# A graph network on one core: VectorE's 16-bit comparisons in two parts, and the node features reloaded from ScalarE's queue

## The chip, the cores and the metric

The kernel runs on one core of a Trainium2 chip. The metric is the device time of one execution in microseconds (us), as the median of several runs. Engines go by their profile names: PE is TensorE (PEld its weight loads), DVE VectorE, ACT ScalarE, POOL GpSimd, SP SyncE; a "q" behind a name means the engine's DMA queue.

## What is computed

Two graph layers over 6250 nodes of 128 features and 206250 edges. Cut to what matters:

```python
edge_index = stack([src, dst])            # 206250 edges, sorted by dst
h = relu(layernorm(x))
x = x + gcn(h, edge_index)                # layer 0: h W_lin W_gcn, weighted by degrees,
                                          # summed over edges into dst, + b, layernorm, relu
h = relu(layernorm(x))                    # layer 1: attention with 4 heads
q = h Wq + bq;  k = edge_attr_128 Wk + bk;  v = edge_attr_128_n2 Wv + bv
score = <q[src], k> / sqrt(32)            # softmax over the edges with one src
x = x + segment_sum(softmax(score) * v, src) Wo + bo
```

Layer 0 sums over the edges by `dst`, for which the edges come in order. Layer 1 groups them by `src`, for which they don't, so the kernel sorts the two rows of attributes of every edge by `src`.

## The kernel before, in words

Nodes are handled in tiles of 128, of which there are 49 (50 with padding, `NT`), edges in 202 *steps* (`STEPS`) of 8 columns (`STREAMS`) of 128. One program per engine runs through five stages in order, without a barrier between them; semaphores alone order the work.

*Front:* constants, loads, and counts of edges per group of 32 source nodes.

*Edge stage* (`scatter_stage`). Two things run side by side. First the sorting: in each of 202 rank steps VectorE compares the keys of 8 columns with a ruler (`tile_hots`, line 396, 1568 elements of 16 bits into one of three buffers `among`), TensorE ranks them (line 940), VectorE multiplies and ScalarE sums (lines 786 to 794, 694) to the row of the table `table_s` to which each edge's attributes go. SyncE loads these attributes into a ring of three steps (`load_rows`, line 590, and `load_numbers`, line 579), and GpSimd sends them off, in 8 indirect DMAs a step (`scatter_rows`, line 615). GpSimd may lag behind the ranks: it makes 114 of the 202 steps in this stage, 114 to 135 in the node stage and the rest in layer 1 (`POOL_STEPS`). SyncE loads the rows of a step when those of three steps before have been sent.

Second, layer 0. From rank step 16 on come 101 batches of degree comparisons (line 849: one of 2048 elements, `hot_p`, and one of 800, `hot_t`). Rank step 44 gives `starts` (line 872). From step 47 to step 200 there are 196 batches of edges, each with two comparisons on VectorE (line 904 with 2048 elements and line 907 with 1568), 16 matmuls (line 1026) whose results ScalarE copies out (line 733), and for every fourth batch the sums of a node tile on TensorE (line 1045), which VectorE adds up (line 913). The keys of the edges come by 25 gathers (line 766), which stand in GpSimd's program between the scatters, the first behind step 31 after `starts`. From the fourth on, each waits until TensorE has used the batch that was three before it. `tile_summed` counts node tiles.

The comparisons of edges lie in memory of the node features `x` (`xres`), which are overwritten and loaded again at the end of the stage.

*Node stage* (`nodes_stage`): VectorE normalizes layer 0's sums in 5 batches of 10 tiles and adds the reloaded features (line 1324, the 17th us of the stage). TensorE, ScalarE and VectorE make from each tile the query matrices G (lines 1341, 1383), and ScalarE stores them. GpSimd meanwhile sends steps 114 to 135.

*Layer 1* begins when SyncE has seen the first 136 steps sent (`FIRST_STEPS`), all G stored and x stored (line 1582 and after). It runs 400 units of TensorE work. GpSimd's remaining steps are paced by these units. The *output* follows.

Before the change SyncE's program in the node stage waits for the last tile's sum, issues the two DMAs of the reload (line 1281), and then goes on with the rows of steps 117 to 138. ScalarE's program has in the same place, behind a wait that has long been met, three small multiplications for biases.

Of the kernel before, what the change touches and what calls it, by code (L numbers as in the profile page):

```python
# [24 lines left out]
ALU = mybir.AluOpType  # L25
# [3 lines left out]
P = 128  # L29
# [8 lines left out]
TILES = -(-N // P)  # L38
NT = TILES + TILES % 2
SN = P // HEADS  # L40
PARTS = P // SN
STILES = -(-N // SN)
# [27 lines left out]
HC = 16  # L70
# [5 lines left out]
STREAMS = 8  # L76
# [10 lines left out]
GW = TILES * GN  # L87
# [37 lines left out]
AMONG = 3  # L125
BATCH_T, GSTS = 10, 4
ROWS_EVERY = 23 / 8
AHEAD = {"l1_summed": 2}
FUSED = 1
assert USED <= COLS and COLS % (2 * SC) == 0 and COLS % HC == 0 and HOT_STEPS == 2 * NT + 1 and PAD_KEY // P >= TILES  # L130
assert TILES < KW and 4 * GW <= 512 and GROUPS_T % HC == 0 and HOTS_K % 2 == 0 and 2 * KW_NODES >= 8 + 7 and N // 8 * 8 <= N < P * P
assert (STEPS - POOL_STEPS[1]) * ROWS_EVERY <= STILES and STILES % 2 == 0 and GW % 2 == 0
X_OVERWRITTEN = -(-3 * COLS // D)
# [12 lines left out]
def need(eng, sem, count):  # L146

    if not isinstance(count, int) or count > 0:
        eng.wait_ge(sem, count)
# [67 lines left out]
def in_pairs(ap, n):  # L217

    return ap.rearrange("p c (a w) -> p c a w", a=1).to_broadcast([P, ap.shape[1], n // 2, 2])


def node_tiles(ap):
    return ap.rearrange("(t p) d -> p t d", p=P)
# [169 lines left out]

def tile_hots(m, dve, i):

    dve.tensor_tensor(m["among"][i % AMONG].rearrange("p (s t w) -> p s t w", s=STREAMS, w=2),
                      m["ruler"][:, :].rearrange("p (a t w) -> p a t w", a=1, w=2).to_broadcast([P, STREAMS, STILES // 2, 2]),
                      in_pairs(m["keys_t"][:, i, :, :], STILES), ALU.is_equal).then_inc(m["hot_ready"], 1)


def part_base(m, dve, c, part):
# [217 lines left out]
def scatter_stage(nc, m):  # L619
# [32 lines left out]
    def key_event(b):  # L652
        return b + (0 if b == 0 else QUADS * (HOTS_K * b - HOTS_K // 2))
# [33 lines left out]
    def scalar(act):  # L687
        def sums(i):

            for h in range(2):  # L690
                act.wait_ge(m["selected"], 2 * i + h + 1)
                for k in range(STREAMS // 2 - h * FUSED):
                    at = m["products"][:, h, k, :]
# [75 lines left out]
    def vector(dve):  # L769
        c = Chain(dve, m["dve_chain"], m["chain_at"])  # L770
# [72 lines left out]
        def degree_hots(j):  # L843
            k = j % 2
            need(dve, m["deg_summed"], j - 1)
            if j == 0:
                dve.wait_ge(m["planes_stored"], 32)
            for hot_n, which, n in ((m["hot_p"], 0, P), (m["hot_t"], 1, NT)):
                last = dve.tensor_tensor(hot_n[:, k, :, :].rearrange("p c (n w) -> p c n w", w=2),  # L849
                                         m["iota_l"][:, 0:n].rearrange("p (a n w) -> p a n w", a=1, w=2).to_broadcast([P, HC, n // 2, 2]),  # L850
                                         in_pairs(m["of_node"][which][:, j * HC:(j + 1) * HC, :], n), ALU.is_equal)
            last.then_inc(m["deg_hot"], 1)

        def starts(i):
# [43 lines left out]
        def edge_hots(j):  # L898
            k, b, at = j % 2, j // HOTS_K, j % HOTS_K * HC
            dve.wait_ge(m["group_read"], key_event(b) + 1)  # L900
            if j > 1:
                dve.wait_ge(m["group_summed"], quad_event(j - 2, QUADS - 1) + 1)
            keys = m["edge_keys"][:, b % 2, :, :]
            dve.tensor_tensor(m["hot_l"][:, k, :, :].rearrange("p c (n w) -> p c n w", w=2),  # L904
                              m["iota_l"][:, :].rearrange("p (a n w) -> p a n w", a=1, w=2).to_broadcast([P, HC, P // 2, 2]),
                              in_pairs(keys[:, at:at + HC, :], P), ALU.is_equal)
            last = dve.tensor_tensor(m["hot_w"][:, k, :, :].rearrange("p c (n w) -> p c n w", w=2), m["ruler_w"][:, :, :].rearrange("p c (n w) -> p c n w", w=2),
                                     in_pairs(keys[:, P + at:P + at + HC, :], GW), ALU.is_equal)
            last.then_inc(m["hots_ready"], 1)

        def add_up(t):
# [355 lines left out]
def nodes_stage(nc, m):  # L1267
# [3 lines left out]
    def part(b):  # L1271
        return slice(b * BATCH_T, (b + 1) * BATCH_T)
# [3 lines left out]
            scatter_rows(m, pool, i, None)  # L1276

    def sync(sp):
        sp.wait_ge(m["tile_summed"], TILES)
        for k, (first, end) in enumerate(((0, BATCH_T), (BATCH_T, X_OVERWRITTEN))):  # L1280
            sp.dma_start(m["xres"][:, first:end, :], node_tiles(m["x"][first * P:end * P, :])).then_inc(m["x_again_loaded"][k], 16)
        for i in range(POOL_STEPS[0] + KRING, POOL_STEPS[1] + KRING):
            load_rows(m, sp, i, m["rows_loaded"])
            load_numbers(m, sp, i)
# [78 lines left out]
    def scalar(act):  # L1363
        def root(b, which):
            act.wait_ge(m["sqrt_asked"], 2 + 2 * b + which)
            nc.scalar.activation(m["std"][:, part(b)], m["var"][:, part(b)], ACT.Sqrt).then_inc(m["sqrt_done"], 1)

        def hidden(t):
            if t % BATCH_T == 0:
                act.wait_ge(m["norm_ready"], 3 + 2 * (t // BATCH_T))  # L1370
            need(act, m["h2_transposed"], t - 1)
            nc.scalar.activation(m["hs"][:, t % 2, :], m["work"][:, t, :], ACT.Relu, scale=m["rstd"][:, t:t + 1]).then_inc(m["h2_ready"], 1)

        def turned(t):
            act.wait_ge(m["h2_transposed"], t + 1)
            need(act, m["q_summed"], t - 1)
            nc.scalar.copy(m["hT"][:, t % 2, :], m["bank"][t % 2][:, 0:P]).then_inc(m["h2T_ready"], 1)

        def taken(t):
            u, v = t % 2, t % GSTS  # L1380
            act.wait_ge(m["G_summed"], t + 1)
            need(act, m["G_stored"][v], t // GSTS * 16)
            nc.scalar.copy(m["gst"][:, v, :, :].rearrange("d q n -> d (q n)"), m["bank"][4 + u][:, :]).then_inc(m["G_ready"], 1)

        def queries(t):
            u = t % 2
            act.wait_ge(m["q_summed"], t + 1)
            need(act, m["G_summed"], t - 1)
            for h in range(HEADS):
                last = nc.scalar.activation(m["qm"][:, u, :, h, :], m["bank"][2 + u][:, 0:P].rearrange("d (q n) -> d q n", q=PARTS), ACT.Identity,  # L1390
                                            scale=m["qscale"][:, h:h + 1], bias=m["query_bias"][:, h:h + 1])
            last.then_inc(m["q_ready"][u], 1)

        def stored(t):
            act.wait_ge(m["G_ready"], t + 1)
            act.dma_start(m["G_dram"][t * PARTS * P:(t + 1) * PARTS * P, :].rearrange("(q d) n -> d q n", q=PARTS),
                          m["gst"][:, t % GSTS, :, :]).then_inc(m["G_stored"][t % GSTS], 16)
        def residual(b):

            act.wait_ge(m["x_ready"], b + 1)  # L1400
            act.dma_start(node_tiles(m["x_dram"])[:, part(b), :], m["xres"][:, part(b), :]).then_inc(m["x_stored"], 16)
        for u in range(KRING):
            act.wait_ge(m["rows_loaded"][u], 48 * (SHIFT_STEPS // KRING + 1))
        nc.scalar.mul(m["query_bias"][:, :], m["qscale"][:, :], m["w"]["bq"][:, 0:1])
        nc.scalar.mul(m["key_bias"][:, :], m["qscale"][:, :], m["w"]["bk"][:, 0:1])
        nc.scalar.mul(m["hT"][:, 1, :].rearrange("d (h n) -> d h n", h=HEADS), column(m["qscale"][:, :], [P, HEADS, SN]), m["w"]["bk"][:, 0:1])
        act.wait_ge(m["w_transposed"], 2)
        nc.scalar.copy(m["hT"][:, 0, :], m["bank"][7][:, 0:P]).then_inc(m["wT_ready"], 1)
        act.wait_ge(m["w12_summed"], 2)
        nc.scalar.copy(m["bias_q"][:, :], m["bank"][7][:, P:P + HEADS])  # L1410
        nc.scalar.copy(m["bias_c"][:, :], m["bank"][7][:, P + HEADS:P + HEADS + 1]).then_inc(m["w12_ready"], 1)
        act.wait_ge(m["w12_ready"], 2)
        for which in range(2):
            root(0, which)
        hidden(0)
        hidden(1)
        turned(0)
        hidden(2)
        turned(1)
        for t in range(NT):  # L1420
            b, stage = t // BATCH_T + 1, t % BATCH_T
            if b < NT // BATCH_T and stage in (2, 6):
                root(b, stage // 4)
            if t + 3 < NT:
                hidden(t + 3)
            if t + 2 < NT:
                turned(t + 2)
            if t % 2 == 0:
                queries(t + 1)
            if t > 0:  # L1430
                stored(t - 1)
            if t % BATCH_T == 2:
                residual(t // BATCH_T)
            taken(t)
        stored(NT - 1)
# [831 lines left out]
```

## Time and profile before

| | |
|---|---|
| median of 3 timed runs | 3205.29 us (3205.01 to 3205.69) |
| span of the profiled execution | 3957.7 us |
| PE, DVE, ACT, POOL busy in it | 2767.7, 2395.6, 1877.8, 1943.5 us |
| edge stage, to the last tile's sum | up to 2205.8 us |
| node stage, to the first load of layer 1 | 2205.8 to 2469.3 us |
| layer 1 and output | 2469.3 to 3957.7 us |

The profile's execution is 752 us longer than the timed ones. What lies around its span isn't told by it. Busy time is that of an engine's own instructions; a wait is charged to what ended it. "Another core or an unknown queue", or "remote", is a wait for whose end the profile finds no instruction near it in time. The program runs on one core.

### The profile page before, as it was taken

Reading aid. Unit: us, or ns where it says so; the run is one execution under the profiler, and the core shown is the slowest. Engines: PE = TensorE matmul, PEld = TensorE weight load, DVE = VectorE, ACT = ScalarE, POOL = GpSimd, SP = SyncE. Lnnn points to the kernel's source line nnn. Section 1 sums busy time; section 2 is a strip of 40 time slices with the busy share of each in tenths; the row PEclk is TensorE's granted clock in tenths of the full one; section 3 lists DMA queues with packets and bytes.
Section 4 is the critical chain, followed back from the end, with each engine's and each line's share of the span. In section 5 each row is a group of like instructions: output and inputs, shape, how many; then the busy total and the mean of one; then the engine's idle time right before and its main releaser. Section 6 shows DMA issues by size and latency. Waiting matters only on the chain.

```text
span 3957.7 us, 63127 instructions
## 1 busy us (share of the span) xinstructions
PE 2767.7 (70%) x20446; PEld 1988.9 (50%) x20446; DVE 2395.6 (61%) x4644; ACT 1877.8 (47%) x6123; POOL 1943.5 (49%) x1876
## 2 busy tenths in 40 slices
PE   3343566374756647565608572999999999999998
PEld 2112343142433324343305340777877777788888
DVE  7575688264745646565409880455555555688887
ACT  0232347263645546455408451455554455566664
POOL 5786606635444354454660475577777777100000
PEclk8555667687888878787859775999999999999999
DMA  3655513534343343433550596999999999777771
GB/s 118 197 163 157 154 34 98 172 92 140 102 132 110 100 136 109 125 120 106 160 158 1 175 282 206 316 342 347 357 341 339 339 345 341 232 222 222 222 222 58
DMA packets 551829, 751.11 MB, mean 190 GB/s; under 512 B 192202, under 2 KB 427806, under 8 KB 551498
## 3 DMA queue, kind: packets, MB, share of 16 engines
q1 hardware_dynamic: 422458, 439.00, 37.4%
q0 software_dynamic: 96160, 291.60, 19.9%
q10 hardware_dynamic: 32880, 16.39, 1.4%
q8 instruction: 172, 2.82, 0.3%
q14 instruction: 159, 1.30, 0.1%
HBM read 500.16 MB, written 246.06 MB: 189 GB/s over the span
## 4 chain that ended last, share of the span: by engine, by line
PE 54%; another core or an unknown queue 16%; DVE 10%; issue 9%; ACT 9%; DMA 0%; DVEq 0%; SPq 0%; ACTq 0%
PE bank L1622 10%; PE bank L1649 9%; PE bank L1045 9%; PE bank L1631 5%; PE bank L1026 5%; PE bank L1640 4%; PE bank L940 4%; ACT row_base L694 3%; ACT work L733 3%; PE bank L1616 2%; DVE parts L849 2%; PE bank L1997 1%; PE bank L987 1%; DVE qm L1341 1%
## 5 line engine op out<-in xcount | busy, mean ns | idle before, releaser
L615 POOL DMA_INDIRECT table_s<-ring,place x1612 | 1753.0, 1087 | 833.4 <-issue 452.1
L733 ACT CAST work<-bank 128x392 bf16<-128x392 f32 x784 | 361.3, 498 | 753.4 <-remote 508.2
L1026 PE MATMUL bank<-xres 128*128 128x98 bf16 x3136 | 263.8, 219 | 645.7 <-issue 320.5
L694 ACT ACTIVATE row_base<-row_base 128x196 f32<-128x196 f32 x1414 | 495.8, 355 | 195.0 <-DVE row_base L786 147.9
L786 DVE TENSOR_TENSOR row_base<-bank,among_all 128x784 f32<-128x784 f32 x202 | 196.1, 971 | 621.3 <-remote 346.2
L1026 PEld LDWEIGHTS bank<-xres 128*128 128x128 bf16 x3136 | 182.6, 103 | 737.3 <-issue 339.9
L1045 PE MATMUL bank<-parts,work 128*128 128x384 bf16 x2401 | 503.2, 368 | 0.0
L1684 ACT COPY exT<-bank 128x384 f32<-128x384 f32 x596 | 268.6, 483 | 452.9 <-PE bank L1640 219.9
L1622 PE MATMUL bank<-kT,G 128*128 128x512 f32 (+2 forms) x1192 | 477.1, 509 | 3.0 <-ACT kT L1677 2.5
L1649 PE MATMUL bank<-kv_rows,exT 128*128 128x129 f32 x3576 | 476.0, 279 | 0.5 <-issue 0.2
L1725 DVE TENSOR_REDUCE gmax<-bank 128x1 f32<-128x384 f32 (+1 forms) x400 | 301.1, 753 | 235.5 <-PE bank L1622 155.8
L1649 PEld LDWEIGHTS bank<-kv_rows,exT 128*128 128x128 f32 x3576 | 440.8, 195 | 1.4 <-issue 0.9
L1677 ACT COPY kT<-bank 128x384 f32<-128x384 f32 x596 | 275.4, 485 | 174.8 <-PE bank L1631 169.0
L1045 PEld LDWEIGHTS bank<-parts,work 128*128 128x128 bf16 x2401 | 254.4, 109 | 183.4 <-issue 79.1
L1631 PE MATMUL bank<-ident,kv_rows 128*128 128x128 f32 x1788 | 300.6, 281 | 51.7 <-ACT exT L1684 26.8
L766 POOL DMA_INDIRECT key_rows<-table_k,starts x25 | 26.9, 1076 | 581.5 <-PE bank L1026 472.8
L1102 DVE SCALAR_TENSOR_TENSOR place<-kv_rows,iota_h 128x768 bf16<-128x768 f32 (+1 forms) x392 | 295.9, 755 | 16.3 <-DMA kv_rows<-table_s 15.6
L1693 ACT ACTIVATE ex<-bank,shift 128x384 f32<-128x384 f32 (+1 forms) x400 | 292.9, 732 | 0.0
L1631 PEld LDWEIGHTS bank<-ident,kv_rows 128*128 128x128 f32 x1788 | 212.6, 142 | 158.3 <-issue 81.6
L904 DVE TENSOR_TENSOR xres<-iota_l,edge_keys 128x2048 bf16<-128x2048 f16 x196 | 238.9, 1219 | 86.6 <-remote 55.3
L940 PE MATMUL bank<-among_all,not_before 128*128 128x392 bf16 x808 | 201.4, 372 | 110.8 <-DVE row_base L786 68.8
L694 ACT ACTIVATION_READ_ACCUMULATOR row_base<-row_base 128x1 f32 x1414 | 268.0, 190 | 0.0
(299 smaller groups left out, 4088.9 us busy)
## 6 DMA issues: line engine op xcount, KB each, us to landing
kv_rows<-table_s SPq DMA_DIRECT2D x196, 816.0 KB
ring<-in_kv SPq DMA_DIRECT2D x278, 512.0 KB
kv_rows<-table_s SPq DMA_DIRECT2D x204, 408.0 KB, 4.0
ring<-in_kv POOLq DMA_DIRECT2D x124, 512.0 KB
table_s<-ring,place POOLq DMA_INDIRECT x1612
G<-G_dram SPq DMA_DIRECT2D x400, 64.0 KB
G_dram<-gst ACTq DMA_DIRECT2D x50, 256.0 KB
x_dram<-xres ACTq DMA_DIRECT2D x5, 640.0 KB
```

Of the source, the lines that this page charges most:

```text
L615: pool.indirect_dma_start(out=m["table_s"], out_offset=bass.IndirectOffsetOnAxis(ap=m["place"][0:n, i, k:k + 1], axis=0), in_=m["ring"][0: ...
L694: last = nc.scalar.activation(at, at, ACT.Identity, accum_out=m["place_f"][:, i % 2, h * STREAMS // 2 + k:h * STREAMS // 2 + k + 1])
L733: nc.scalar.copy(m["blocks"][:, t % 2, :, at:at + 4 * GN].rearrange("p h (g w) -> p g h w", w=GN), m["bank"][4 + e % 2][:, 0:4 * GW].rearr ...
L940: return pe.matmul(m["banks"][:, b, 0:LANES_BANK], weights[:, :], m["among"][i % AMONG][:, b * LANES_BANK:(b + 1) * LANES_BANK], start=Fal ...
L1026: last = pe.matmul(m["bank"][4 + e % 2][:, g * GW:(g + 1) * GW], m["hot_l"][:, k, x * 4 + g, :], m["hot_w"][:, k, x * 4 + g, :], start=(g ...
L1045: last = pe.matmul(out, m["blocks"][:, t % 2, h, :], m["parts"][:, h, :, :].rearrange("p k d -> p (k d)"), start=False, stop=(h == TILES - 1))
L1102: return dve.scalar_tensor_tensor(out=out, in0=keys.to_broadcast(shape), scalar=first_node, in1=iota.to_broadcast(shape), op0=ALU.subtract ...
L1622: last = pe.matmul(out[:, first:end], m["G"][:, ring(n, GSLOTS), :], keys[:, first:end], start=False, stop=True, skip_group_check=True)
L1631: last = pe.transpose(turned[e % TURNS][:, j * P:(j + 1) * P], m["kv_rows"][:, slot(n) + h, j, 0:D], m["ident"][:, :])
L1649: last = pe.matmul(out, m["exT"][:, of, j * P:(j + 1) * P], m["kv_rows"][:, slot(n) + h, j, D:D + VW], start=(h == 0 and j == 0), stop=(h ...
L1693: nc.scalar.activation(m["ex"][:, :, :].rearrange("p h e -> p (h e)")[:, of * SGE:(of + wide) * SGE], of_scores(n), ACT.Exp, bias=m["shift ...
L1725: dve.tensor_reduce(gmax, of_scores(n), AX_X, ALU.max).then_inc(m["reduced"], 1)
```

## The change

Each long 16-bit comparison of VectorE is issued as two, each over half of the columns (`HOT_PARTS = 2`): lines 396, 904, 907 and the long form of 849. The short form of 849 stays whole. The semaphore is raised by the last of them. The order on VectorE stays, except that 904's and 907's halves alternate. And the two DMAs of the reload, with the wait for the last tile's sum, move from SyncE's program to ScalarE's, ahead of its first wait in the node stage.

```diff
+HOT_PARTS = 2
 def tile_hots(m, dve, i):
-    dve.tensor_tensor(m["among"][i % AMONG].rearrange("p (s t w) -> p s t w", s=STREAMS, w=2),
-                      m["ruler"][:, :].rearrange("p (a t w) -> p a t w", a=1, w=2).to_broadcast([P, STREAMS, STILES // 2, 2]),
-                      in_pairs(m["keys_t"][:, i, :, :], STILES), ALU.is_equal).then_inc(m["hot_ready"], 1)
+    n = STREAMS // HOT_PARTS
+    for k in range(0, STREAMS, n):
+        last = dve.tensor_tensor(m["among"][i % AMONG].rearrange("p (s t w) -> p s t w", s=STREAMS, w=2)[:, k:k + n, :, :],
+                                 m["ruler"][:, :].rearrange("p (a t w) -> p a t w", a=1, w=2).to_broadcast([P, n, STILES // 2, 2]),
+                                 in_pairs(m["keys_t"][:, i, k:k + n, :], STILES), ALU.is_equal)
+    last.then_inc(m["hot_ready"], 1)
...
-            for hot_n, which, n in ((m["hot_p"], 0, P), (m["hot_t"], 1, NT)):
-                last = dve.tensor_tensor(hot_n[:, k, :, :].rearrange("p c (n w) -> p c n w", w=2),
+            for hot_n, which, n, parts in ((m["hot_p"], 0, P, HOT_PARTS), (m["hot_t"], 1, NT, 1)):
+                for x in range(0, HC, HC // parts):
+                    last = dve.tensor_tensor(hot_n[:, k, x:x + HC // parts, :].rearrange("p c (n w) -> p c n w", w=2),
...
+            n = HC // HOT_PARTS
+            for x in range(0, HC, n):
+                dve.tensor_tensor(m["hot_l"][:, k, x:x + n, :].rearrange("p c (n w) -> p c n w", w=2),
...
+                last = dve.tensor_tensor(m["hot_w"][:, k, x:x + n, :].rearrange("p c (n w) -> p c n w", w=2),
...
     def sync(sp):
-        sp.wait_ge(m["tile_summed"], TILES)
-        for k, (first, end) in enumerate(((0, BATCH_T), (BATCH_T, X_OVERWRITTEN))):
-            sp.dma_start(m["xres"][:, first:end, :], node_tiles(m["x"][first * P:end * P, :])).then_inc(m["x_again_loaded"][k], 16)
         for i in range(POOL_STEPS[0] + KRING, POOL_STEPS[1] + KRING):
...
+        act.wait_ge(m["tile_summed"], TILES)
+        for k, (first, end) in enumerate(((0, BATCH_T), (BATCH_T, X_OVERWRITTEN))):
+            act.dma_start(m["xres"][:, first:end, :], node_tiles(m["x"][first * P:end * P, :])).then_inc(m["x_again_loaded"][k], 16)
         for u in range(KRING):
             act.wait_ge(m["rows_loaded"][u], 48 * (SHIFT_STEPS // KRING + 1))
```

## Rows read from the trace of the kernel before

**Rows 1.** The page: its header, and the chain that ended last, by engine.

```profile
span 3957.7 us, 63127 instructions
...
PE 54%; another core or an unknown queue 16%; DVE 10%; issue 9%; ACT 9%; DMA 0%; DVEq 0%; SPq 0%; ACTq 0%
```

**Rows 2.** The chain in order of time (start, length, what), its longest piece.

```profile
1979.58 65.40 another core or an unknown queue
```

**Rows 3.** Stretches: from:to, length, busy us and count by engine, granted clock, DMA.

```profile
core 0: us, PE busy (x) PEld busy (x) DVE busy (x) ACT busy (x) POOL busy (x), PEclk, DMA share, GB/s
82.80:500.00 417.20, 164.58 (x1365) 92.24 (x1363) 271.84 (x446) 114.00 (x570) 292.48 (x252) 0.58 0.56 169
500.00:633.00 133.00, 88.81 (x829) 52.34 (x829) 118.03 (x190) 67.95 (x307) 21.88 (x12) 0.67 0.07 21
2469.30:3463.00 993.70, 941.59 (x6912) 773.84 (x6913) 520.09 (x1078) 506.90 (x1041) 649.37 (x704) 0.98 0.93 330
3463.00:3957.70 494.70, 483.11 (x3810) 420.49 (x3808) 403.32 (x1288) 304.32 (x806) 0.00 (x0) 0.99 0.66 189
```

**Rows 4.** Groups by line in 2091.5 to 2191.2: one 786 each rank step.

```profile
L786 DVE TENSOR_TENSOR row_base<-bank,among_all 128x784 f32<-128x784 f32 x17 | 16.5, 970 | 9.5 <-PE bank L940 5.9 <-ACT row_base L694 3.5
```

**Rows 5.** Timeline (start, length, engine, line) around the node stage; idle time in brackets.

```profile
2205.80 1.36 SPq L1281 DMA_DIRECT2D xres<-in_x  x2
...
2221.84 1.69 POOL L615 DMA_INDIRECT table_s<-ring,place  x1 [159.48 <-DMA ring<-sources]
...
2222.73 1.49 DVE L1324 SCALAR_TENSOR_TENSOR xres<-work,xres 128x1280 f32<-128x1280 f32 x1
...
2235.72 0.41 DVE L1341 TENSOR_SCALAR qm<-bank,w_bq,qscale 128x128 f32<-128x128 f32 x1
...
2366.19 0.41 DVE L1341 TENSOR_SCALAR qm<-bank,w_bq,qscale 128x128 f32<-128x128 f32 x1 [5.08 <-PE bank L1447]
...
2437.69 0.97 POOL L615 DMA_INDIRECT table_s<-ring,place  x1 [0.30 <-issue]
```

**Rows 6.** The scatters alone (line 615) in two stretches of the node stage.

```profile
2222.00:2367.00 145.00, 116.05 (x96) 0.71 0.89 267
...
2377.90:2449.00 71.10, 54.19 (x56) 0.50 0.78 239
```

**Rows 7.** All scatters: least, median, longest in ns, first and last start.

```profile
L615 POOL DMA_INDIRECT table_s<-ring,place x1612: 905/969/4776, 87.6 to 3386.8; - x180
```

**Rows 8.** GpSimd's waits: for what, us in total, times, longest.

```profile
POOL key_rows L766 <- PE bank L1026: 472.8, 21, 31.0
...
POOL key_rows L766 <- DVE starts L872: 107.9, 1, 107.9
```

**Rows 9.** Timeline, scatters beside VectorE's instructions in the edge stage.

```profile
1957.01 0.97 POOL L615 DMA_INDIRECT table_s<-ring,place  x1 [0.30 <-issue]
1957.03 0.97 DVE L786 TENSOR_TENSOR row_base<-bank,among_all 128x784 f32<-128x784 f32 x1 [11.37 <-remote]
...
1960.19 1.22 DVE L904 TENSOR_TENSOR xres<-iota_l,edge_keys 128x2048 bf16<-128x2048 f16 x1
...
1960.83 1.42 POOL L615 DMA_INDIRECT table_s<-ring,place  x1 [0.30 <-issue]
1961.32 0.97 DVE L907 TENSOR_TENSOR xres<-ruler_w,edge_keys 128x1568 bf16<-128x1568 f16 x1
...
1962.21 0.97 DVE L396 TENSOR_TENSOR among_all<-ruler,keys_t 128x1568 bf16<-128x1568 bf16 x1
1962.56 1.46 POOL L615 DMA_INDIRECT table_s<-ring,place  x1 [0.30 <-issue]
```

**Rows 10.** Groups by line and shape to 2206 (count, busy us, mean ns, idle before).

```profile
L904 DVE TENSOR_TENSOR xres<-iota_l,edge_keys 128x2048 bf16<-128x2048 f16 x196 | 238.9, 1219 | 86.6 <-remote 55.3 <-PE bank L1026 27.8 <-ACT edge_keys L726 3.4
...
L849 DVE TENSOR_TENSOR parts<-iota_l,parts 128x2048 bf16<-128x2048 f16 x101 | 123.3, 1220 | 84.5 <-remote 47.9 <-issue 26.0 <-PE bank L995 10.5
...
L849 DVE TENSOR_TENSOR parts<-iota_l,parts 128x800 bf16<-128x800 f16 x101 | 57.4, 568 | 0.0
```

## What was predicted, and how

> **What bounds the kernel now.** I read the page's header and its chain of work first. The profiled execution spans 3957.7 us, the timed runs have a median of 3205.29, so the profile is 752 us longer, and 16% of its chain (633 us) is charged to "another core or an unknown queue" [rows 1]. The piece in [rows 2] shows of what kind it is: for 65.4 us the chain waits for nothing that the profile names. I take these stretches as belonging to the profiled execution. That is an assumption, resting on the two sizes being alike. So no stretch's length is carried over as it stands; the timed run is put together from the undisturbed parts.
>
> *Layer 1* lasts from 2469.3 to 3957.7, with TensorE busy 941.6 + 483.1 = 1425 us of 1488 [rows 3]. I take 1440. Layer 1 then begins at 3205 - 1440 = 1765 in a timed run, whatever lies around the span included (bounds 1717 and 1780).
>
> *The VectorE chain.* VectorE is busy 271.8 us in 82.8 to 500 and 118.0 of the 133 us in 500 to 633, where it runs at its own pace [rows 3]. All of it at that density (0.887) takes 439 us, so the first edge comparison would come at 522, and `starts` (line 872, 20 us earlier) at about 502. The 17 rank steps in 2091.5 to 2191.2, with GpSimd idle, take 5.86 us each [rows 4]; 153 more are 897 us, the last tile 15: the edge stage ends at 1434. The node stage needs 160 us in the trace up to the query step of tile 42, and a pair of tiles takes (2366.19 - 2235.72)/21 = 6.2 us there, so 3 more pairs and the store make 185 [rows 5]. This chain would let layer 1 begin at 1434 + 185 = 1619, which is 146 us too early for 1765. Something else ends last.
>
> *GpSimd.* Layer 1 begins when 136 steps are scattered (line 1582). A scatter takes 1.27 us start to start where VectorE is idle (56 in 71.1 us) and 1.51 in the node stage (96 in 145 us) [rows 6]. From the first one at 87.6 [rows 7], 32 steps at about 1.5 bring GpSimd to 472, where its first gather waits for `starts` until 502 (it waits there in the trace, too: 107.9 us [rows 8]). Then come 104 steps of 8 scatters and 25 gathers: 857 x 1.27 = 1088, so 1590. To reach 1765, 175 us are missing, 0.20 us for each of the 857. That lies between 0 and the 0.24 of the node stage, so GpSimd's path fits the timed runs, and it ends last.
>
> *What the 0.20 is* can be seen in [rows 9]. Beside line 786, which reads a bank of PSUM, a scatter takes 0.97. Beside line 904, begun at 1960.19 and done at 1961.41, it takes 1.42 and ends 0.84 after it; beside line 396 it takes 1.46 and again ends 0.84 after its end. A scatter that begins inside one of the comparisons is held to that instruction's end. The first of the two got through while line 907 followed directly behind line 904: it waits for one instruction, not for the queue.
>
> **The change, part by part.** *Extra instructions:* one for each run of line 396 (202), of 849's long form (101), of 904 and of 907 (196 each): 695 [rows 10]. Their price: line 904 takes 1.219 us for 2048 elements, 849's short form 0.568 for 800, so 0.522 ns an element and 0.15 fixed; consecutive ones overlap by 0.09 (904 starts at 1960.19, 907 at 1961.32, with 1.22 busy) [rows 9, 10]. That leaves 0.06 each; from the starts of 904, 907 and 396 (1.13 and 0.89 apart for 2048 and 1568 elements) it comes to 0.11. I take 0.06, which rests on whole durations, and keep 0.11: 42 us in all (76 at most). Some 145 of them lie ahead of `starts`, on GpSimd's path by its wait there: +9 us (16). The other 550 (33 us) lie on the VectorE chain, which would end its edge stage at 1476 and let layer 1 begin at 1661. They are hidden by GpSimd's later end; without that cover they cost 33.
>
> *Shorter holds:* a scatter falling at random into an instruction of length L loses L/2, so the loss goes with the sum of L squared over two per rank step. With 1.27 pairs of 904 and 907 a step and one 396, before: 1.27 x (1.22² + 0.97²)/2 + 0.97²/2 = 2.01 in 5.86 us. After, with halves of 0.69 and 0.56: 1.27 x (0.69² + 0.56²) + 0.56² = 1.32 in 6.07. The loss falls to 0.63 of what it was (as randomly placed scatters would have it; the 0.20 found above is smaller than the 0.34 that this gives, since a held scatter sets the place of the next). Between `starts` and the end of the edge stage GpSimd makes (1434 - 502)/1.47 = 634 issues, some 22 of them gathers, so 0.20 x 0.37 x 612 = 45. The bounds are 0 (the half behind starts before the scatter gets in) and all of 0.20 x 612 = 122. The node stage's comparisons with 1280 elements are untouched.
>
> *The reload* (two DMAs, 1.36 us of issue on SyncE [rows 5]) moves behind ScalarE's last edge work and ahead of three small multiplications; what waits behind it is ScalarE's copy for the query bias, due 25 us before its first use, so 1 to 2 us there cost nothing. On SyncE it stood ahead of the row loads of step 117, and behind those of step 116, which wait for the scatters of step 113. In the trace GpSimd stood 159.5 us for these rows until the last tile was summed [rows 5]. By the sum above, at 1434 GpSimd has reached step 32 + 612/8 = 108 in a timed run, so it never stands there; the reload is late instead (step 113 is done 6 x 8 x 1.47 = 71 us on, and line 1324 wants it after 17). That delays the chain that has 146 us to spare. I count nothing either way; the cover is GpSimd's end again.
>
> *Sum:* layer 1 begins at 1765 + 9 - 45 = 1729, later than the chain's 1661. Forecast 3205 - 36 = **3169 us**. Its own range: 3214 if no hold gets shorter; 3101 if they shrink until the chain is last, at 1661.
>
> **Rivals.** *GpSimd is early and stands at step 117, as in the profile.* For: the 159.5 us. Against: the edge stage ended at 2206 there, against 1434. Then the end is the last tile plus 233 us (2205.8 to the scatter of 2437.69 [rows 5]); freed of the wait, the chain ends last, 42 + 185 against 233: 3199, or less where VectorE's idle tenth takes up some of the 42.
>
> *The halves free nothing.* What holds the scatter stays taken from one half to the next, so that it waits as long as before. Against: the scatter that got in ahead of line 907 [rows 9]. It would leave +9: 3214. The Trainium skill, SBUF — State Buffer, "Who interferes with whom", says that a two-input operation like these holds up what GpSimd reads and, as an inference, not the writing of descriptors. By that rule scatters would not be held and splitting would bring nothing, also about 3214. The trace disagrees as far as it goes, with 1.42 and 1.46 against 0.97.
>
> *The chain paces GpSimd (the slower side).* A gather of keys waits until TensorE has used the batch three before; in the trace that took 472.8 us in 21 waits [rows 8]. If the edge chain is the later one in timed runs, 9 + 33 us come on GpSimd's path, less some 6 us for the steps behind the last gather: 3241. It decides from the point at which GpSimd reaches a gather before the chain has reached that batch. Against: as summed, GpSimd comes to its last gather (behind step 103) at 502 + 591 x 1.47 = 1371, and TensorE has used the batch three before by rank step 176, at 522 + 128 x 5.86 = 1272.
>
> **How the numbers follow.** Chances: forecast 0.52 (of it 0.05 within 0.2% and 0.02 above), standing at step 117 0.16 (half of it within 0.2%), halves free nothing 0.15 (0.04 within 0.2%), chain paces 0.13, the rest (a mix) 0.04. Two tenths of a per cent, 6.4 us, is about what a measurement of this kernel can tell. Faster: 0.45 + 0.08 + 0.02 = 0.55; same 0.05 + 0.08 + 0.04 + 0.01 = 0.18; slower 0.02 + 0.11 + 0.13 + 0.01 = 0.27. The range reaches from 3101 to 3225: it takes in all but the third rival and half of the rest.
>
> **What would show it.** In the profile after: lines 396, 904, 907 with twice the instructions at 0.56 and 0.69 us; scatters beside them held to less than the 1.42 and 1.46 us of [rows 9], the free ones at 0.97; no long wait of GpSimd for row loads before step 117, the reload on ScalarE's queue at the last tile's end. Wrong would be: scatters as long as before beside the halves; layer 1 waiting for the stored G matrices, not for rows; or a slope other than 0.06 us for an instruction.

## The result, and the profile after

The changed kernel takes **3152.77 us** (median of 4 runs, 3151.74 to 3155.59) against 3205.15 for the kernel before on the same chip: ratio 0.9836, 95% interval 0.9824 to 0.9848. That is 52.4 us less; 36 were forecast.

The profile of before that stands ahead of the prediction was 752 us too long, so the kernel before was profiled once more, unchanged. This second profile spans 3204.1 us, and no unknown queue is left in its chain. All comparisons below are made with it. Starts of steps are read by counting GpSimd's scatters, 8 to a step. The change moves lines: 396, 615, 786, 849, 904 and 907 of before are 399, 619, 790, 854, 911 and 914 after, and a line or two further in some of the runs below.

| us | before, second profile | after |
|---|---|---|
| span | 3204.1 | 3150.0 |
| first gather, behind `starts` | 484.4 | 484.5 |
| step 32 begins | 488.2 | 488.3 |
| step 108 begins | 1457.8 | 1401.7 |
| step 136 begins | 1769.7 | 1716.3 |
| first row load of layer 1 | 1773.65 | 1720.21 |
| last tile added up (VectorE) | 1460.9 | 1442.6 |
| last G matrix copied (ScalarE) | 1694.3 | 1622.7 |

Nothing is won up to step 32 and nothing in layer 1 (1430.5 and 1429.8 us). All of it comes between step 32 and step 108, 969.6 us before and 913.4 after. These are the scatters alone in these steps and in steps 108 to 136, before (from:to, length, GpSimd's busy us and count, granted clock, DMA share, GB/s):

```profile
488.20:1457.80 969.60, 751.00 (x609) 0.97 0.56 172
1457.80:1769.70 311.90, 243.65 (x224) 0.63 0.84 256
```

and after:

```profile
488.30:1401.70 913.40, 696.63 (x609) 0.98 0.60 182
1401.70:1716.30 314.60, 246.30 (x225) 0.70 0.83 254
```

These are 76 steps of 8, so 608 scatters (a 609th stands at the edge of the stretch, with some 0.03 us). One took 751.00/608 = 1.235 us and takes 1.146. A free one takes 0.97, so the mean hold fell from 0.265 us to 0.176, and 54 of the 56 us are GpSimd's busy time. In steps 108 to 136 a scatter takes 1.088 and 1.100 us: nothing is won there.

VectorE's halves are what [rows 10] let expect (groups by line and shape up to 1445: count, busy us, mean ns, idle before):

```profile
L911 DVE TENSOR_TENSOR xres<-iota_l,edge_keys 128x1024 bf16<-128x1024 f16 x392 | 267.3, 682 | 3.4 <-ACT edge_keys L730 3.4
L914 DVE TENSOR_TENSOR xres<-ruler_w,edge_keys 128x784 bf16<-128x784 f16 x392 | 218.9, 559 | 0.0
L399 DVE TENSOR_TENSOR among_all<-ruler,keys_t 128x784 bf16<-128x784 bf16 x404 | 208.7, 556 | 1.4 <-PEq L524 1.0
```

VectorE is busy 2432.7 us in place of 2387.5: 45.2/695 = 0.065 us for each extra instruction.

*How a whole comparison holds scatters* is seen best in a row of them. The timeline of before, second profile:

```profile
816.21 1.22 DVE L904 TENSOR_TENSOR xres<-iota_l,edge_keys 128x2048 bf16<-128x2048 f16 x1
...
816.81 1.46 POOL L615 DMA_INDIRECT table_s<-ring,place  x1 [0.30 <-issue]
...
817.34 0.97 DVE L907 TENSOR_TENSOR xres<-ruler_w,edge_keys 128x1568 bf16<-128x1568 f16 x1
...
818.23 1.21 DVE L904 TENSOR_TENSOR xres<-iota_l,edge_keys 128x2048 bf16<-128x2048 f16 x1
...
818.57 1.71 POOL L615 DMA_INDIRECT table_s<-ring,place  x1 [0.30 <-issue]
...
819.37 0.96 DVE L907 TENSOR_TENSOR xres<-ruler_w,edge_keys 128x1568 bf16<-128x1568 f16 x1
...
820.25 0.96 DVE L396 TENSOR_TENSOR among_all<-ruler,keys_t 128x1568 bf16<-128x1568 bf16 x1
...
820.59 1.47 POOL L615 DMA_INDIRECT table_s<-ring,place  x1 [0.30 <-issue]
```

The first scatter is let in at the end of 904 (817.43) and is done 0.84 us later. Its successor begins 0.30 us after that, 1.14 us behind 904's end. With line 907 in between, the next long comparison begins 0.80 us behind that same end (818.23), so the successor lands 0.34 us inside it and is held to its end (819.44), and the next one lands 0.34 us inside line 396. A held scatter puts its successor where it is held again. The same after, in halves:

```profile
801.18 0.56 DVE L914 TENSOR_TENSOR xres<-ruler_w,edge_keys 128x784 bf16<-128x784 f16 x1
...
801.50 1.08 POOL L619 DMA_INDIRECT table_s<-ring,place  x1 [0.30 <-issue]
...
801.66 0.68 DVE L911 TENSOR_TENSOR xres<-iota_l,edge_keys 128x1024 bf16<-128x1024 f16 x1
...
802.26 0.56 DVE L914 TENSOR_TENSOR xres<-ruler_w,edge_keys 128x784 bf16<-128x784 f16 x1
...
802.74 1.03 DVE L399 TENSOR_TENSOR among_all<-ruler,keys_t 128x784 bf16<-128x784 bf16 x2
802.88 1.25 POOL L619 DMA_INDIRECT table_s<-ring,place  x1 [0.30 <-issue]
```

The scatter of 801.50 is let in at 801.74, where the first half of 907's old work ends, with the second half of 904's already running. That of 802.88 gets in between the two halves of line 399 (802.74 + 0.56 + 0.84 = 804.14; it is done at 804.13). Counted over the 608 scatters of steps 32 to 108: 59 took longer than 1.70 us before and were held 59.7 us, 230 took 1.00 to 1.70 us, 101.4 us of hold in all. After, these are 6 with 18.3 us and 329 with 88.3 us. The long holds go, but for the six beside VectorE's fp32 operations of 3200 elements; there are more of the short ones. All 289 of before and all 335 of after end 0.84 to 0.89 us behind the end of an instruction of VectorE with two operands in SBUF.

### The profile page after: what moved, and what is told of

The parts are those of the page before. It is cut to its first block, busy times and chain, and to the rows that moved or that the text cites. A ratio compares the mean times of both kernels' runs of the same rounds, so it can differ in the third digit from the quotient of the medians.

```text
span 3150.0 us, 63822 instructions
## 1 busy us (share of the span) xinstructions
PE 2629.6 (83%) x20446; PEld 1924.6 (61%) x20446; DVE 2432.7 (77%) x5339; ACT 1867.9 (59%) x6124; POOL 2053.0 (65%) x1876
## 4 chain that ended last, share of the span: by engine, by line
PE 71%; DVE 8%; ACT 6%; POOL 5%; issue 5%; DMA 2%; SPq 0%; DVEq 0%; POOLq 0%; ACTq 0%
PE bank L1630 13%; PE bank L1657 13%; PE bank L1053 12%; PE bank L1639 7%; PE bank L948 7%; PE bank L1648 6%; PE bank L1034 5%; POOL table_s L619 5%; ACT work L737 3%; PE bank L1624 3%; DVE parts L854 3%; PE bank L2005 1%; PE bank L995 1%; DMA ring<-sources 1%; DVE row_base L794 1%
## 5 line engine op out<-in xcount | busy, mean ns | idle before, releaser
L619 POOL DMA_INDIRECT table_s<-ring,place x1612 | 1844.6, 1144 | 508.7 <-issue 456.8
L1657 PE MATMUL bank<-kv_rows,exT 128*128 128x129 f32 x3576 | 465.8, 275 | 0.1
L1657 PEld LDWEIGHTS bank<-kv_rows,exT 128*128 128x128 f32 x3576 | 431.4, 192 | 0.5 <-issue 0.5
L1053 PE MATMUL bank<-parts,work 128*128 128x384 bf16 x2401 | 421.9, 326 | 0.0
L1034 PE MATMUL bank<-xres 128*128 128x98 bf16 x3136 | 248.6, 211 | 110.6 <-ACT work L737 73.5
L1053 PEld LDWEIGHTS bank<-parts,work 128*128 128x128 bf16 x2401 | 227.0, 98 | 134.3 <-issue 0.7
L1034 PEld LDWEIGHTS bank<-xres 128*128 128x128 bf16 x3136 | 172.0, 99 | 199.5 <-ACT work L737 139.5
L911 DVE TENSOR_TENSOR xres<-iota_l,edge_keys 128x1024 bf16<-128x1024 f16 x392 | 267.3, 682 | 3.4 <-ACT edge_keys L730 3.4
L1648 PE MATMUL bank<-ident,ex 128*128 128x128 f32 x1788 | 261.2, 273 | 1.7 <-ACT ex L1701 1.6
L1630 PEld LDWEIGHTS bank<-kT,G 128*128 128x128 f32 x1192 | 196.0, 191 | 95.0 <-issue 94.2
```

The costliest lines, as they stand in the source:

```text
L619: pool.indirect_dma_start(out=m["table_s"], out_offset=bass.IndirectOffsetOnAxis(ap=m["place"][0:n, i, k:k + 1], axis=0), in_=m["ring"][0: ...
L1034: last = pe.matmul(m["bank"][4 + e % 2][:, g * GW:(g + 1) * GW], m["hot_l"][:, k, x * 4 + g, :], m["hot_w"][:, k, x * 4 + g, :], start=(g ...
L1053: last = pe.matmul(out, m["blocks"][:, t % 2, h, :], m["parts"][:, h, :, :].rearrange("p k d -> p (k d)"), start=False, stop=(h == TILES - 1))
L1630: last = pe.matmul(out[:, first:end], m["G"][:, ring(n, GSLOTS), :], keys[:, first:end], start=False, stop=True, skip_group_check=True)
L1648: last = pe.transpose(turned[e % TURNS][:, j * P:(j + 1) * P], m["ex"][:, of, j * P:(j + 1) * P], m["ident"][:, :])
L1657: last = pe.matmul(out, m["exT"][:, of, j * P:(j + 1) * P], m["kv_rows"][:, slot(n) + h, j, D:D + VW], start=(h == 0 and j == 0), stop=(h ...
```

## The experiments

Each ratio is against the kernel before, run on the same chip beside it. "Hold" is the mean of the 608 scatters of steps 32 to 108 less 0.97 us, from the same view as above. The runs stand on several chips, on which the kernel before took 3201.6 to 3207.6 us, so rows are compared with each other through their ratios.

| kernel | median us | ratio (95%) | hold, us | first row load of layer 1 | last tile |
|---|---|---|---|---|---|
| before, again | 3205.87 (1 run) | - | 0.265 | 1773.6 | 1460.9 |
| after | 3152.77 | 0.9836 (0.9824 to 0.9848) | 0.176 | 1720.2 | 1442.6 |
| halves, reload on SyncE | 3153.44 | 0.984 (0.9824 to 0.9856) | 0.174 | 1721.1 | 1444.0 |
| reload alone | 3203.38 | 1.0001 (0.9991 to 1.001) | 0.264 | 1771.2 | 1457.3 |
| quarters | 3223.76 | 1.0061 (1.0045 to 1.0078) | 0.257 | 1789.1 | 1506.2 |
| quarters in a row | 3274.08 | 1.0216 (1.0192 to 1.024) | 0.351 | 1841.4 | 1526.7 |
| edge lines in quarters | 3209.96 | 1.0026 (1.0009 to 1.0043) | 0.273 | 1779.7 | 1474.4 |
| edge lines in halves | 3140.66 | 0.9806 (0.979 to 0.9822) | 0.160 | 1709.7 | 1440.7 |
| line 786 in four | 3219.71 | 1.0057 (1.004 to 1.0074) | 0.283 | 1787.1 | 1473.1 |
| edge halves, fp32 in two | 3127.93 | 0.9752 (0.9736 to 0.9768) | 0.152 | 1698.0 | 1442.7 |
| line 904 alone in halves | 3142.57 | 0.9804 (0.9788 to 0.9821) | 0.152 | 1706.9 | 1441.7 |
| edge halves in a row | 3147.01 | 0.9815 (0.9799 to 0.9832) | 0.164 | 1712.7 | 1439.7 |

### The kernel before, again

No edit.

> The kernel before, unchanged, for a second profile, hoped to be without the stretches of the first one that no engine accounts for. Theory of the holds: the span comes near 3200 us, scatters of the edge stage lie beside whole comparisons and are held longer than the 0.177 us a scatter of the changed kernel (steps 32 to 108), about 0.23 us; GpSimd reaches step 108 around 1450 us and never stands for the rows of step 117; the first row load of layer 1 waits for scatters, around 1772 us against 1720 us after. Rival (GpSimd stands at step 117): a wait of some 50 us for ring rows before step 117, and holds as long as after.

Holds of 0.265 us, step 108 at 1457.8, layer 1 at 1773.65. There is no wait of GpSimd ahead of step 117: from 500 us to step 136 it waits nowhere for more than 0.31 us, neither in this profile nor in that of the changed kernel. Instead the reload is late: its two DMAs stand on SyncE at 1526.91, 66 us behind the last tile. Timeline of before, second profile:

```profile
1526.91 2.63 SPq L1281 DMA_DIRECT2D xres<-in_x  x2
...
1532.84 1.49 DVE L1324 SCALAR_TENSOR_TENSOR xres<-work,xres 128x1280 f32<-128x1280 f32 x1 [54.72 <-DMA xres<-in_x]
```

So GpSimd is the later one, as the theory of the holds had it, and its rival falls.

### The two parts of the change, each alone

Halves, with the reload left on SyncE (label e2); and the reload moved, with the comparisons whole (e3). The edit of e3, cut:

```diff
-        sp.wait_ge(m["tile_summed"], TILES)
-            sp.dma_start(m["xres"][:, first:end, :], ...)
+        act.wait_ge(m["tile_summed"], TILES)
+            act.dma_start(m["xres"][:, first:end, :], ...)
```

> The comparisons in two halves, the reload still on SyncE. Theory of the holds: all of the gain, 3150 to 3156 us. Rival (standing at step 117): GpSimd reaches step 117 at 1508 us, after the last tile's sum at 1443 us, so the rival would need it to stand in the kernel before alone; if the reload carries the gain, this one stays near 3205 us.

> The reload on ScalarE's queue, the comparisons whole. Theory of the holds: no change, 3202 to 3208 us. Rival (standing at step 117): 3153 to 3180 us.

The halves alone carry all of it, the reload alone nothing. The reload does what its move promises: the last G matrix is copied at 1634.4 in place of 1694.3, 60 us earlier, and VectorE's wait of 54.7 us is gone. Layer 1 begins 2.4 us earlier, less than single runs of one kernel lie apart (3201.47 to 3207.0 us for the kernel before on that chip). What it then waits for is seen in the waits of the reload alone, 1440 to 1800 (for what, us in total, times, longest):

```profile
DVE place L1102 <- DMA kv_rows<-table_s: 144.5, 3, 141.5
```

and in those of before, second profile, same stretch:

```profile
DVE place L1102 <- DMA kv_rows<-table_s: 89.8, 3, 86.0
...
DVE xres L1324 <- DMA xres<-in_x: 54.7, 1, 54.7
```

The 54.7 us are paid at another place. What this shows: with 60 us taken from the chain of VectorE, TensorE and ScalarE the time stays, so GpSimd's step 136 sets the end.

### Quarters

```diff
-HOT_PARTS = 2
+HOT_PARTS = 4
```

> Four parts in place of two. Theory of the holds: by the sum of squares the loss of a rank step falls from 1.32 to 1.02 us, so 0.177 us a scatter becomes 0.137, 34 us less over some 860 issues; 290 more instructions ahead of `starts` put it 17 us later, with GpSimd waiting for it; the other 1100 put the VectorE chain's end 66 us later, to about 1690 us, still hidden. About 3136 us, 17 us faster than with two. Rival (a hold does not go with the instruction's length but is a fixed price for every meeting): holds as long as with two parts, 3170 us or more.

Both expectations have it wrong: 3223.76, slower than before. The rival's "3170 us or more" is met, but not its reason, a hold as long as with halves. `starts` comes 12 us later (GpSimd waits 40.3 us for it), and the hold is 0.257 us, nearly what it was before. The extra instructions now make VectorE the edge stage's pace, 6.27 us a rank step in steps 60 to 160: VectorE hardly waits for ranks any more (0.3 us in 510 to 1440). And in the timeline a scatter is held past several ends:

```profile
1007.65 0.35 DVE L914 TENSOR_TENSOR xres<-ruler_w,edge_keys 128x392 bf16<-128x392 f16 x1
1007.67 3.49 POOL L619 DMA_INDIRECT table_s<-ring,place  x1 [0.30 <-issue]
...
1007.92 0.41 DVE L911 TENSOR_TENSOR xres<-iota_l,edge_keys 128x512 bf16<-128x512 f16 x1
...
1008.25 0.35 DVE L914 TENSOR_TENSOR xres<-ruler_w,edge_keys 128x392 bf16<-128x392 f16 x1
...
1008.53 0.41 DVE L911 TENSOR_TENSOR xres<-iota_l,edge_keys 128x512 bf16<-128x512 f16 x1
1008.86 0.35 DVE L914 TENSOR_TENSOR xres<-ruler_w,edge_keys 128x392 bf16<-128x392 f16 x1
1009.13 1.17 DVE L399 TENSOR_TENSOR among_all<-ruler,keys_t 128x392 bf16<-128x392 bf16 x4
1010.23 0.96 DVE L790 TENSOR_TENSOR row_base<-bank,among_all 128x784 f32<-128x784 f32 x1
```

This scatter is done at 1011.16, 0.86 us behind the end of line 399's last quarter: it was let in at none of the ends in between. Holds of over 0.73 us make up 102.1 us here.

### Quarters in another order

All four of line 904, then all four of 907 (e5, as the quarters otherwise); the same with 396 and 849 in halves (e6):

```diff
             for x in range(0, HC, n):
                 dve.tensor_tensor(m["hot_l"][:, k, x:x + n, :] ...
+            for x in range(0, HC, n):
                 last = dve.tensor_tensor(m["hot_w"][:, k, x:x + n, :] ...
```

> Four parts as in the run before, with the order alone changed: the four of line 904 behind one another, then the four of 907, in place of alternating. In the alternating run a pair of parts starts every 0.61 us, and a scatter released at the end of a part begins its successor 0.84 + 0.30 = 1.14 us later, 0.08 us ahead of the second next pair's end; 119 of its held scatters began 0.06 to 0.08 us ahead of an end and missed it. Theory of the rhythm: with parts 0.34 us and 0.27 us apart, 1.14 us lie 0.2 us ahead of an end, so that this end lets the scatter in: at most 0.11 us of hold a scatter (steps 32 to 108) against 0.258, first load of layer 1 at about 1690 us, where the VectorE chain ends, 3120 us. Rival (short parts don't let a scatter in, whatever the order): 0.25 us, 3220 us.

> Lines 904 and 907 in four parts, each line's four behind one another; 396 and 849 in two, as in the changed kernel. VectorE's step in the edge stage grows by 5.1 instructions of 0.063 us to 6.12 us, over the 5.95 us of TensorE's, so the chain ends 26 us later, at 1649 us, and `starts` stays at 484 us. Theory of the rhythm: 0.12 us of hold a scatter against 0.177 with halves, first load of layer 1 at 1685 us, 3115 us. Rival (short parts don't let a scatter in): holds of 0.2 us or more, 3165 us or more.

The theory of the rhythm, as I had put it, falls: holds grow to 0.351 and 0.273 us. Its observation stands, and a count over the traces gives it a size. Take the scatters of steps 32 to 108 that begin inside a 16-bit comparison with another right behind it. Before and after together, 27 aren't let in at the first end that they meet, all begun at most 0.067 us ahead of it, and 463 are, all begun at least 0.066 us ahead of it. With quarters far more miss it: 211 of 384 in the run with alternating quarters, 174 of 391 in e5 and 168 of 368 in e6, against 7 of 302 in the changed kernel. In the changed kernel the 5 that then meet a second end are let in there. In the three runs with quarters 277 are let in at the second end, and the 208 that miss it too are all held through the rest of the row, until an instruction that reads PSUM follows, as line 790 does above. The other order doesn't avoid these starts, and most of e5's don't lie 0.2 us ahead of an end, as its expectation had put them. In the front stage, quarters of line 849 let scatters in (mean 1.129 us in steps 0 to 32, against 1.231 before). What decides at the second end, and why no later one lets a scatter in, is left open.

### Which halves count

Lines 904 and 907 in halves, 396 and 849 whole (e7); line 904 alone (e10); as e7, with both halves of 904 ahead of both of 907 (e11). The edit of e10:

```diff
-            n = HC // HOT_PARTS
+            n = HC // 2
             for x in range(0, HC, n):
                 dve.tensor_tensor(m["hot_l"][:, k, x:x + n, :] ...
-                last = dve.tensor_tensor(m["hot_w"][:, k, x:x + n, :] ...
+            last = dve.tensor_tensor(m["hot_w"][:, k, :, :] ...
```

> Halves on lines 904 and 907 alone; 396 and 849 whole. Theory of the holds, by the sum of squares: 1.47 us a rank step in place of 2.01 whole and 1.32 with all halves, so 0.266 us a scatter becomes 0.195, 43 us less over the 608 scatters of steps 32 to 108: 3160 us. Rival (line 396, the last comparison ahead of instructions that don't hold, gives nothing by its halves): 3152 us. Rival (each half gives by its share of instructions, 392 of 695): 3175 us.

> Only line 904 in halves; 907, 396 and 849 whole. By the sum of squares 1.67 us a rank step of 2.01: 0.221 us a scatter of steps 32 to 108, 27 us less than before: 3176 us. Rival (the gain of the halves is the holds over 0.73 us, which are 58.9 us in the kernel before and 18.3 in the changed one, and of which 44 begin inside line 904 or just at its start): those go with 904's halves alone, 40 us less: 3162 us.

> As the run with edge halves alone (3140.7 us), with the order alone changed: both halves of 904, then both of 907. Theory of the holds by lengths alone: 0.16 us a scatter of steps 32 to 108, 3141 us. Rival (when in the sequence a scatter begins decides, as the two orders of the quarters differed by 50 us): another 0.02 us a scatter or more in either direction, 10 us or more away from 3141 us.

Edge halves alone are faster than the change, 3140.66, though their interval and that of the change (0.979 to 0.9822, 0.9824 to 0.9848) all but touch. Line 904's 196 halves alone are as good, 3142.57. The sum of squares fails both times: it gave 0.195 and 0.221 us of hold, and the runs show 0.160 and 0.152. It holds for scatters that fall anywhere, and these don't, as the row of held ones above shows. The rival of e10 is nearer, but too small as well (3162): besides the long holds, 59.7 us before and 28.6 in e10, the short ones go down, from 101.4 to 63.8. A hold that goes takes the holds of its successors with it. The row of held scatters suggests it, and e10 bears it out at line 396, which is whole there: 108 scatters are held to its end before, for 59.8 us, and 50 in e10, for 26.1. In e7 the long holds are 18.0 and the short ones 79.4 us, much the same in sum.

The halves of 396 and 849 cost the changed kernel some 10 us against e7: 0.3% through the ratios, and steps 32 to 108 take 903.6 us there in place of 913.4. Line 396's own holds do get shorter (21.0 us in place of 30.0), but those at the ends of 904's halves grow from 21.5 to 34.8 and those of 907's from 35.2 to 40.1. The order of the halves shows no difference beyond the intervals (0.9815 and 0.9806), far less than e11's rival asked for.

### More instructions, no comparison split

Line 786, which reads PSUM, in four pieces, on the kernel before:

```diff
-                    dve.tensor_tensor(m["products"][:, h, :, :] ..., m["banks"][:, at, 0:LANES_BANK], ...)
+                    for s in range(STREAMS // 2):
+                        lanes = slice(s % 2 * STILES, (s % 2 + 1) * STILES)
+                        last = dve.tensor_tensor(m["products"][:, h, s, :], m["banks"][:, at.start + s // 2, lanes], ...)
```

> The kernel before, with line 786, which reads PSUM and beside which a scatter takes 0.97 us, made in four instructions in place of one: 606 more on VectorE, and no comparison split. Theory: the holds stay (0.26 us a scatter), and the extra 0.18 us a rank step lie under TensorE's pace in the edge stage, 0 to 7 us on the way to `starts`: 3203 to 3212 us. Rival (extra instructions stand on the path that ends last): 3235 us. Rival (any shorter instruction on VectorE lets scatters in sooner): under 3190 us.

3219.71, between the expectations. The holds of steps 32 to 108 don't get shorter, 0.283 us, so the gain of the change, which arises there, is not one of any shorter instruction. (In steps 0 to 32 a scatter takes 1.194 us in place of 1.231, and the wait for `starts` takes that up.) But the 606 instructions aren't free: `starts` makes GpSimd wait 13.6 us in place of 1.4, step 32 begins 1.8 us later, and steps 32 to 108 take 981.9 in place of 969.6 us. Only the place where the 14 us arise is shown, not why scatters are held a little more.

### Long fp32 operations in two pieces

On top of e7, the six operations with 3200 elements (lines 890 to 896 of before) and the node stage's with 1280 in two pieces, for example:

```diff
-                c(dve.tensor_tensor(acc, acc, row("b_gcn"), ALU.add))
+                c(two(lambda p: dve.tensor_tensor(acc[:, p, :], acc[:, p, :], row_of(m["w"]["b_gcn"][:, :], half), ALU.add)))
```

> Halves on lines 904 and 907 (396 and 849 whole, as in the run with edge halves alone), and besides them VectorE's six fp32 operations of 3200 elements (lines 890 to 896) and the node stage's fp32 operations of 1280 elements in two pieces each. Theory of the holds, for any long operation of VectorE with two operands in SBUF: in the run with edge halves alone six scatters of the edge stage were held 18.0 us in all by the 3200-element ones, and scatters of steps 108 to 136 were held 34.2 us; half as long, the first lose some 9 us, the second some 13. First load of layer 1 at 1709.7 - 22 = 1688 us, 3119 us. Rival (only the 16-bit comparisons let a scatter in between two parts): 3141 us.

3127.93: other long operations with two operands in SBUF hold scatters, too, and give part of the hold back when they are halved. The sizes fall short: 4.3 us in place of 9 at the six, 8.3 in place of 13 in steps 108 to 136, as the rows of e7 and then of this run show (scatters alone, as above). At three of the six cut operations a scatter stayed held through both pieces, as long as with the whole ones (4.11, 3.65 and 2.83 us; 3.80, 3.59 and 2.75 in e7); at the other three none was held for more than 1.16 us (2.38 to 2.76 in e7). The 34.2 us of the expectation are 30.9 by the first of the rows (248.16 - 224 x 0.97).

```profile
1389.40:1705.80 316.40, 248.16 (x224) 0.72 0.82 252
```

```profile
1385.90:1694.10 308.20, 239.86 (x224) 0.73 0.85 259
```

This version beats both kernels, by 2.5% and, through the ratios, by 0.8%.

## Why the prediction was right, point by point

**The 752 us** of the first profile belonged to that execution, as assumed. The second profile's chain has these shares:

```profile
PE 54%; POOL 19%; issue 8%; DVE 8%; DMA 4%; ACT 3%; SPq 1%; DVEq 0%; POOLq 0%; ACTq 0%
```

After, GpSimd's share of the chain is 5%. That doesn't mean that it no longer ends last: it begins its scatters back to back up to step 136, and the chain leaves it for TensorE only where the end of an instruction of ScalarE, which it hadn't waited for, falls by chance into its usual 0.30 us between two scatters:

```profile
1434.85 0.97 POOL L619 DMA_INDIRECT table_s<-ring,place  x1 [0.30 <-ACT place L701]
```

**GpSimd ends last: right.** Layer 1 was put at 1765 for the kernel before and began at 1773.65. The reload alone shows it by experiment.

**The VectorE chain: wrong, without effect.** It was taken to run at VectorE's own 5.86 us a rank step, so that 33 us of extra instructions would come on top. It runs at 5.94 (steps 60 to 160, 589.7 to 1183.6), before and after alike. VectorE has idle time there (510 to 1440 of before, second profile: PE, PEld, DVE, ACT, POOL busy):

```profile
510.00:1440.00 930.00, 812.85 (x6715) 505.96 (x6716) 853.20 (x1348) 768.28 (x3079) 744.39 (x610) 0.98 0.56 174
```

and after:

```profile
510.00:1440.00 930.00, 825.32 (x6854) 513.90 (x6852) 897.29 (x1907) 779.06 (x3121) 731.85 (x651) 0.99 0.61 186
```

Idle are 77 us before and 33 after; the 44 us of new work lie in them. And the chain ended 18 us earlier in place of 42 later, since before it had waited for GpSimd: TensorE uses the keys of the last five gathers 2.6 to 6.7 us after the gather was begun (the last: begun at 1409.6, used at 1416.4). In the changed kernel these are 42 to 51 us. The waits of before between 1230 and 1420 name it:

```profile
PE bank L1017 <- DMA key_rows<-table_k,starts: 12.9, 3, 10.5
```

**`starts`: mis-sized.** It was put at 502, from a density of VectorE's work, with 9 us of extra instructions ahead of it on GpSimd's path. It is done at 484.12 before and 484.20 after. GpSimd's waits for it, before and after:

```profile
POOL key_rows L766 <- DVE starts L872: 1.4, 1, 1.4
```

```profile
POOL key_rows L770 <- DVE starts L877: 3.2, 1, 3.2
```

The 145 extra instructions there cost nothing: VectorE was busy 363.5 of the 396 us from 88.5 to 484.5, and is 373.3 after. The term of +9 was 0.

**The hold: mechanism right, size too small.** 0.20 us was spread over all 857 issues of steps 32 to 136. It is 0.265 in steps 32 to 108 and 1.088 - 0.97 = 0.12 in steps 108 to 136. The factor of 0.63 came out as 0.176/0.265 = 0.66. So 45 us were forecast and 56.2 came. That the factor was met so well is luck in part: where it was tried with other pieces, the sum of squares missed. By it line 904's halves would give about half of the gain, 907's 0.3 and 396's 0.2 of it. In the runs 904's alone give all, and 396's, with 849's, take some of it back.

**The reload: right**, in its mechanism (66 us late, 71 forecast; 54.7 us of waiting at line 1324, 71 - 17 = 54 forecast) and in its price of nothing.

**The sum:** +9 - 45 = -36 was 0 - 56.2 + 2.7 (steps 108 to 136) = -53.5 at the first row load. Of the 16 us between 3169 and 3152.8, about 9 are the term at `starts` and 11 the hold, less the 2.7.

**The rivals.** GpSimd doesn't stand at step 117 in either kernel. That the halves free nothing is refuted by the runs with halves and the reload on SyncE, with edge halves and with line 904 alone. By the inference in the Trainium skill's SBUF — State Buffer, "Who interferes with whom", that a two-input operation leaves the writing of descriptors alone, nothing would have been held; but the indirect DMA of GpSimd waits for such operations, with 1.46 and 1.71 us in place of 0.97. Whether it is held in reading its places from SBUF, which the section would allow, or in writing descriptors, no run here tells. What the same page of the Trainium skill says under "SBUF: two separate sides" of an operation of VectorE with two SBUF inputs and one of GpSimd that reads SBUF, that whichever starts first has the shared ports for its whole instruction, agrees with the 0.84 to 0.89 us that always pass from the end of an instruction to the scatter's; in the quarters a scatter can wait through several instructions. The chain that paces GpSimd was the wrong way round: GpSimd paced the chain.

## What to carry to other kernels

Where GpSimd's indirect DMAs set the end and VectorE has idle time, look in the timeline for those that last longer than their shortest, and see which of VectorE's instructions they end behind: halving one such line, line 904, gave all of the gain, and halving lines 396 and 849 as well took some 10 us back. Read where the successor of a held one begins, since in these runs a rhythm, not chance, decided what was held next; and measure finer pieces before believing in them, since quarters lost all that halves had won. A cover is best tested by taking work away from the chain that is thought to be covered, as the reload alone did: 60 us less on the chain, and the time stood still.

## What the runs showed of the hardware

A scatter that begins less than about 0.065 us before the end of one of VectorE's 16-bit comparisons misses that end when the next one follows directly (25 of 25 begun under 0.064 us ahead, before and after), and one that begins earlier is let in there (461 of 461 begun 0.075 us or more ahead). Where the pieces are 0.35 and 0.41 us long, it can miss the second end, too, and is then held until an instruction that reads PSUM follows (208 of 208), 2.5 us of hold in the case shown. That more pieces can hold longer was not expected, and what decides at the second end isn't settled here: length, rhythm and the number in a row were not taken apart. The fp32 operations with two SBUF operands hold a scatter as the 16-bit ones do: in e7 six of 3.47 us held one each, 18.0 us in all. At the first two, with line 396 directly behind, it wasn't let in before the end of 396, though it had begun over 2.8 us ahead of theirs.
